# Two of 17 slots cut to 384 columns, two more gathers a chunk, ranks scanned from half marks, and the filling moved

### What is the reference?

```python
x = x + gnn(adj, layernorm(x));  x = x + ffn(layernorm(x))

# gnn: the first 25 neighbours (lowest index) of each node, maximum over their features
scores = where(adj != 0, -arange(N), -inf);  vals, idx = top_k(scores, 25)
agg = where(valid, X[idx], -inf).max(axis=2)
agg = where(degree <= 25, maximum(agg, 0), agg)
out = relu(concat([X, agg], -1) @ W + b)
# ffn: top 2 of 16 experts, softmax shares
dispatch = top-2 probabilities, normalised
out = sum_e dispatch[e] * ((silu(x @ w1[e]) * (x @ w2[e])) @ w3[e])
```

### What does the change do?

`XG = 2`: for the last tile of each chunk (`XT`) ten neighbours are gathered instead of eight, and slots 0 and 1 cover only the other three tiles (384 of 512 columns). VectorE writes marks of 0.5 instead of 1; the scan adds the previous mark and the current one, so that a neighbour's count is its rank minus 0.5 and other places hold whole numbers, and the multiply with the marks is gone. The scan's second operand is a copy of the marks that ScalarE writes to PSUM. ScalarE makes five one-hots a chunk instead of six. The low parts are made before, not behind, the other work of their slot. The filling is issued at row load 27 instead of 32, ten transfers by SyncE and six by ScalarE instead of twelve and four, and the last routing steps come a tile sooner. At the end VectorE computes the last shares, waits until all expert rows are stored, and only then combines the two quads before the last graph.

```diff
-    ACT_SLOTS = (1, 4, 7, 10, 13, 16)
+    ACT_SLOTS = (1, 5, 8, 11, 14)
-    COUNT_AT, FIND_AT, ROWS_AT = (0, 2, 5, 10), (1, 3, 7, 11), 12
-    REDUCED, FIRST_REDUCED = (4, 9, 12, 15), (8, 11, 13, 16)
+    COUNT_AT, MARKS_AT, FIND_AT, ROWS_AT = (0, 2, 5, 8), (0, 3, 6, 9), (2, 4, 7, 10), 11
+    REDUCED, FIRST_REDUCED = (4, 9, 13, 16), (8, 11, 13, 16)
-    FILL_ACT = range(NE - 4, NE)
+    FILL_SP, FILL_ACT = range(10), range(10, NE)
...
+        def drawn(i):
+            return SG + XG if i == XT else SG
+        def columns(s):
+            return SHORT if s < XG else CH
+        def blocks_of(v, s):
+            return v.rearrange("p (j c) -> p j c", c=CH)[:, :, 0:columns(s)]
...
-        ... PICK_AT, RANKP_AT, RANKD_AT, SEND_AT, MAP_AT = ... (9, 10), 12, 12, 12, 14
+        ... PICK_AT, RANKP_AT, RANKD_AT, SEND_AT, MAP_AT = ... (8, 9), 11, 11, 11, 14
+        FILLING = UN + SEND_AT
...
                 if j == SAFE:
-                    for e in range(NE):
-                        if e not in FILL_ACT:
-                            fill_up(sp, e)
                     sp.wait_ge(s_filled, NE * 16)
...
+                if j == FILLING:
+                    for e in FILL_SP:
+                        fill_up(sp, e)
...
+                for c in range(drawn(i) - SG):
+                    pool.indirect_dma_start(
+                        out=near_x[:, c, :], out_offset=None, in_=feat[:, :],
+                        in_offset=bass.IndirectOffsetOnAxis(ap=nb_row[:, h, CT, c:c + 1].bitcast(u32), axis=0))\
                         .then_inc(s_near[i], 16)
...
+            def copy_marks(k, i):
+                act.wait_ge(s_member, CT * k + i + 1)
+                act.wait_ge(s_running, CT * k + i)
+                act.activation(marks_ps[:, :], marks[:, i % 2, 2:N + 2], ACT.Copy).then_inc(s_copied, 1)
...
-                dve.tensor_scalar(member[:, i, :], adj_in[:, i, :], 0.0, None, ALU.not_equal).then_inc(s_member, 1)
+                dve.tensor_scalar(marks[:, i % 2, 2:N + 2], adj_in[:, i, :], 0.0, 0.5, ALU.not_equal, ALU.mult).then_inc(s_member, 1)
...
-                dve.tensor_tensor_scan(running[:, i, :], member[:, i, :], nought.broadcast_to([P, N]), 0.0, ALU.add, ALU.max)\
+                dve.tensor_tensor_scan(running[:, i, :], marks[:, i % 2, 1:N + 1],
+                                       marks[:, i % 2, 2:N + 2] if first else marks_ps[:, :], 0.0, ALU.add, ALU.add)\
                     .then_inc(s_running, 1)
-            def rank_members(k, i):
-                dve.wait_ge(s_running, CT * k + i + 1)
-                dve.tensor_tensor(member[:, i, :], member[:, i, :], running[:, i, :], ALU.mult).then_inc(s_ranked, 1)
...
+                if i == XT:
+                    last = dve.max_index(found[:, CT, :], wanted_x[:, :], running[:, i, :])
...
+                if i == XT:
+                    dve.tensor_tensor(halves[:, 0:XG, :], halves[:, 0:XG, :], near_x[:, :, :], ALU.max).then_inc(s_half, 1)
...
+                have = SHORT if s <= XG else CH
+                if s == XG:
+                    dve.tensor_copy(agg[:, h, SHORT:CH], bank[ring(h, s)][:, SHORT:CH])
+                dve.tensor_tensor(agg[:, h, 0:have], bank[ring(h, s)][:, 0:have], agg[:, h, 0:have], ALU.max).then_inc(s_max, 1)
...
+            shares(TILES - NB, TILES, 1)
+            for u in range(UN):
+                dve.wait_ge(s_yst[u], 16 * (B + 1))
             for q in range(QUADS - 4, QUADS - 2):
                 combine(q, 0)
                 combine(q, 1)
-            shares(TILES - NB, TILES, 1)
...
-                        last = pe.matmul(bank[r][:, :], xparts[:, h, j, part_, :], onehot[:, r, j * CH:(j + 1) * CH],
+                        last = pe.matmul(bank[r][:, 0:columns(s)], xparts[:, h, j, part_, :], onehot[:, r, j * CH:j * CH + columns(s)],
```

More of the change, by code:

```diff
@@ L38, in build @@
     S = NEIGH - SG
+    XG = 2
+    XT = CT - 1
+    SHORT = CH - P
     NRING = 5
     AHEAD = 3
-    ACT_SLOTS = (1, 4, 7, 10, 13, 16)
+    ACT_SLOTS = (1, 5, 8, 11, 14)
     assert 0 not in ACT_SLOTS
     ACT_N, DVE_N = len(ACT_SLOTS), S - len(ACT_SLOTS)
-    COUNT_AT, FIND_AT, ROWS_AT = (0, 2, 5, 10), (1, 3, 7, 11), 12
-    REDUCED, FIRST_REDUCED = (4, 9, 12, 15), (8, 11, 13, 16)
+    COUNT_AT, MARKS_AT, FIND_AT, ROWS_AT = (0, 2, 5, 8), (0, 3, 6, 9), (2, 4, 7, 10), 11
+    REDUCED, FIRST_REDUCED = (4, 9, 13, 16), (8, 11, 13, 16)
     MERGE_AT, GNN_AT = 3, 6
@@ L57, in build @@
     assert SCALE * np.sqrt(C - 1) < 65504 and HALVES == 2 and SG == 8
-    assert len(ACT_SLOTS) * 2 < S and CT == 4 and ACT_SLOTS[0] < AHEAD < ACT_SLOTS[1]
+    assert XG <= SG // 4 and XG < S and len(ACT_SLOTS) * 2 < S and CT == 4 and ACT_SLOTS[0] < AHEAD < ACT_SLOTS[1]
     BIG = 3.0e38
@@ L99, in build @@
         shared = sb("shared", [P, 4, NB * CH], f16)
-        member = shared[:, 0, :].rearrange("p (t n) -> p t n", t=CT)
-        running = shared[:, 1, :].rearrange("p (t n) -> p t n", t=CT)
-        rank_t = (shared[:, 2, :], sb("rank_t", [P, NB * CH], f16)[:, :])
+        running = shared[:, 0, :].rearrange("p (t n) -> p t n", t=CT)
+        rank_t = (shared[:, 1, :], sb("rank_t", [P, NB * CH], f16)[:, :])
+        marks = shared[:, 2:4, :].rearrange("p r f -> p (r f)")[:, 0:2 * (N + 2)].rearrange("p (r n) -> p r n", r=2)
         wanted = sb("wanted", [P, SG], f16)
-        found = sb("found", [P, CT, SG], u32)
-        valid = sb("valid", [P, CT, SG], f32)
+        wanted_x = sb("wanted_x", [P, SG], f16)
+        found = sb("found", [P, CT + 1, SG], u32)
+        valid = sb("valid", [P, CT + 1, SG], f32)
         floor = sb("floor", [P, 2, CT], f32)
-        nb_row = sb("nb_row", [P, 2, CT, SG], i32)
+        nb_row = sb("nb_row", [P, 2, CT + 1, SG], i32)
         feat_end = sb("feat_end", [P, 1], f32)
         near = sb("near", [P, CT, SG, C], f32)
+        near_x = sb("near_x", [P, XG, C], f32)
         halves = sb("halves", [P, SG // 2, C], f32)
@@ L214, in build @@
         bank = [ctx.enter_context(nc.psum_tensor(f"slot{i}", [P, CH], f32)) for i in range(NRING)]
-        rk_ps = [ctx.enter_context(nc.psum_tensor(f"rk_ps{i}", [P, CH], f32)) for i in range(2)]
+        marks_ps = ctx.enter_context(nc.psum_tensor("marks_ps", [P, N], f32))
+        rk_ps = [marks_ps[:, i * CH:(i + 1) * CH] for i in range(2)]
         fin_ps = ctx.enter_context(nc.psum_tensor("fin_ps", [P, CH], f32))
         y_ps = rk_ps
-        nought = rk_ps[0][:, 0:1]
         s_w = sem("weights_loaded")
@@ L228, in build @@
         s_member = sem("member_done")
+        s_copied = sem("marks_copied")
         s_running = sem("running_count_done")
-        s_ranked = sem("ranks_done")
-        s_nought = sem("nought_ready")
+        s_wanted = sem("wanted_ranks_ready")
         s_top = sem("top_chain")
@@ L330, in gathered @@
         def gathered(b, h):
-            return SG * (2 * b + h + 1)
+            return 2 * b + h + 1
+        def drawn(i):
[4 more added lines that the diff above has]
+            return v.rearrange("p (j c) -> p j c", c=CH)[:, :, 0:columns(s)]
         QUADS = TILES // QT
@@ L339, in build @@
         NEAR_AT, MERGED_AT, PRODUCT_AT, X1_AT, STATS_AT, VAR_AT, RSTD_AT, APPLY_AT = 0, 0, 1, 1, 2, 3, 4, 4
-        TURN_AT, LOGITP_AT, LOGITD_AT, PICK_AT, RANKP_AT, RANKD_AT, SEND_AT, MAP_AT = 6, 7, 8, (9, 10), 12, 12, 12, 14
-        N_CONST = 17
+        TURN_AT, LOGITP_AT, LOGITD_AT, PICK_AT, RANKP_AT, RANKD_AT, SEND_AT, MAP_AT = 6, 7, 8, (8, 9), 11, 11, 11, 14
+        FILLING = UN + SEND_AT
+        N_CONST = 18
         LAST = (B - 1) * NB
@@ L392, in turn @@
             def turn(k, h, i):
-                sp.wait_ge(s_ranked, CT * k + i + 1)
+                sp.wait_ge(s_running, CT * k + i + 1)
                 sp.nop(nofuse=True)
@@ L400, in turn @@
                     sp.nop(nofuse=True)
-                sp.dma_start_transpose(rank_t[h].rearrange("p (j c) -> p j c", j=NB)[:, :, i * P:(i + 1) * P], member[:, i, :])\
+                sp.dma_start_transpose(rank_t[h].rearrange("p (j c) -> p j c", j=NB)[:, :, i * P:(i + 1) * P], running[:, i, :])\
                     .then_inc(s_turned[i], 16)
@@ L445, in _ @@
             sp.wait_ge(s_top, NCHUNK)
+            sp.wait_ge(s_running, CT * NCHUNK)
             for i in range(CT):
@@ L529, in _ @@
                                         pattern=[[1, P]], channel_multiplier=-1))
-            iota(slot_bias[:, :], [[-1, S]], -(SG + 1), 0)
+            iota(slot_bias[:, :], [[-2, S]], -(2 * SG + 1), 0)
             iota(wanted[:, :], [[1, SG]], 1, 0)
+            iota(wanted_x[:, :], [[1, SG]], SG + 1, 0)
             done(pool.memset(one[:, :], 1.0))
@@ L554, in gather @@
                         in_offset=bass.IndirectOffsetOnAxis(ap=nb_row[:, h, i, c:c + 1].bitcast(u32), axis=0))\
+                        .then_inc(s_near[i], 16)
+                for c in range(drawn(i) - SG):
+                    pool.indirect_dma_start(
+                        out=near_x[:, c, :], out_offset=None, in_=feat[:, :],
```

(71 more changed lines are left out.)

### What does the profiler show before the change?

One profiled execution on the slowest core, in us unless ns is written; L12 is line 12 of the kernel. 1 busy time (PEld: TensorE's weight loads), 2 busy tenths in 40 slices (PEclk: granted clock), 3 DMA queues, 4 the chain that ended last, 5 costly groups with the idle time before them and its releaser, 6 DMA issues.

```text
span 1298.0 us, 24421 instructions
## 1 busy us (share of the span) xinstructions
PE 1231.6 (95%) x6928; PEld 708.4 (55%) x6928; DVE 1088.6 (84%) x2096; ACT 956.3 (74%) x1028; POOL 899.9 (69%) x806
## 2 busy tenths in 40 slices
PE   1999999999999999999999999999999987899994
PEld 0444444445444544445444544444445477899994
DVE  7989898989898989898989898889888766457876
ACT  2797978798869886987789688968897654455553
POOL 1777566776787578767876778577768667566665
PEclk9999999999999999999999999999999999899997
DMA  8635333444344424433433343334243423335754
GB/s 231 144 85 128 84 100 82 124 107 95 90 109 111 110 72 120 118 94 80 135 95 91 94 124 93 91 94 122 61 119 115 122 73 89 90 94 174 202 166 147
DMA packets 172995, 145.12 MB, mean 112 GB/s; under 512 B 85218, under 2 KB 151140, under 8 KB 172900
## 3 DMA queue, kind: packets, MB, share of 16 engines
q1 hardware_dynamic: 137984, 87.67, 26.3%
q0 software_dynamic: 25088, 51.50, 14.0%
q10 hardware_dynamic: 9828, 4.94, 1.4%
HBM read 97.80 MB, written 29.44 MB: 98 GB/s over the span
## 4 chain that ended last, share of the span: by engine, by line
PE 58%; DVE 17%; issue 13%; ACT 4%; POOL 3%; DMA 2%; DVEq 1%; SPq 1%; POOLq 0%; ACTq 0%
PE slot L1289 41%; PE slot L1388 9%; DVE onehot L877 5%; PE rk_ps L1397 4%; DVE agg L887 3%; ACT onehot L624 2%; POOL dispatched L563 2%; DVE shared L779 1%; ACT xs L638 1%; POOL near L552 1%; DVE shared L791 1%; PE slot L1372 1%; DVE stats L841 1%; DVE shared L786 1%; PE fin_ps L1312 1%
## 5 line engine op out<-in xcount | busy, mean ns | idle before, releaser
L1289 PE MATMUL slot<-onehot,xparts 128*128 128x512 f16 x4352 | 956.2, 380 | 29.7 <-DVE onehot L877 27.7
L552 POOL DMA_INDIRECT near<-feat,nb_row x512 | 595.4, 1163 | 260.2 <-issue 155.6
L1289 PEld LDWEIGHTS slot<-onehot,xparts 128*128 128x128 f16 x4352 | 425.0, 98 | 528.4 <-issue 36.7
L624 ACT ACTIVATE onehot<-onehot,one 128x2048 f16<-128x2048 f16 x190 | 368.8, 1989 | 0.0
L616 ACT ACTIVATE onehot<-rank_t,slot_bias 128x2048 f16<-128x2048 f16 x96 | 186.7, 1992 | 94.3 <-PE slot L1289 94.3
L887 DVE TENSOR_TENSOR agg<-slot,agg 128x512 f32<-128x512 f32 x256 | 174.7, 682 | 61.0 <-PE slot L1289 56.6
L616 ACT ACTIVATE onehot<-shared,slot_bias 128x2048 f16<-128x2048 f16 x94 | 182.6, 1991 | 49.6 <-PE slot L1289 41.0
L600 POOL DMA_INDIRECT pair_rows<-onehot x144 | 146.9, 1020 | 76.0 <-issue 58.0
L563 POOL DMA_INDIRECT dispatched<-pay,pos_i x128 | 152.7, 1193 | 49.5 <-issue 38.1
L1388 PE MATMUL slot<-onehot,xs 128*128 128x128 f32 x1152 | 156.7, 279 | 6.7 <-DVE xs L1101 5.8
L786 DVE TENSOR_TENSOR_SCAN shared<-shared,rk_ps 128x1024 f16<-128x1024 f16 x64 | 146.3, 2287 | 2.2
(11 more groups left out here) (151 smaller groups left out, 792.0 us busy)
## 6 DMA issues: line engine op xcount, KB each, us to landing
adj_in<-in_adj SPq DMA_DIRECT2D x64, 512.0 KB, 4.3
onehot<-dispatched SPq DMA_DIRECT2D x144, 64.5 KB, 2.1
near<-feat,nb_row POOLq DMA_INDIRECT x512, 2.6
near<-pair_rows SPq DMA_DIRECT2D x14, 512.0 KB, 4.3
xin<-in_x SPq DMA_DIRECT2D x8, 512.0 KB
feat<-xs SPq DMA_DIRECT2D x8, 512.0 KB, 4.1
shared<-in_L_ffn_w SPq DMA_DIRECT2D x2, 2048.0 KB
out<-onehot ACTq DMA_DIRECT2D x14, 256.0 KB, 2.6
```

The lines of the kernel that those rows point to most:

```text
L552: pool.indirect_dma_start(out=near[:, i, c, :], out_offset=None, in_=feat[:, :], in_offset=bass.IndirectOffsetOnAxis(ap=nb_row[:, h, i, c: ...
L624: last = act.activation(part, part, ACT.Relu, bias=one[:, 0:1], scale=-1.0)
L1289: last = pe.matmul(bank[r][:, :], xparts[:, h, j, part_, :], onehot[:, r, j * CH:(j + 1) * CH], start=(j == 0 and part_ == 0), stop=(j == ...
```

### How long did it take before?

| what | value |
|---|---|
| median of 3 runs | 1300.32 us (1298.69 to 1300.98) |
| profiled execution, its time / its span | 1299.81 us / 1298.0 us |
| TensorE busy, share of span | 1231.6 us, 95% |
| VectorE busy | 1088.6 us, 84% |
| ScalarE busy | 956.3 us, 74% |
| GpSimd busy | 899.9 us, 69% |
| slot products (L1289) | 4,352 matmuls, 956.2 us |
| gathers (L552) | 512, 595.4 us busy, 260.2 us idle before |

### What was predicted before the run?

TensorE was taken as the limit while the chunks run. From 1300.3 us it took 20 (28 for narrower slots, 8 given back for GpSimd), 9 for the filling and 3 for start and end: 1268 us, range 1250 to 1288.

### Did it help?

New time over old: 0.9772, so faster.

The kernel after takes 1271.09 us (median of 5 runs, 1268.52 to 1272.07) against 1300.59 us before (5 runs): ratio 0.9772, 95% interval 0.9759 to 0.9785. The profiled execution spans 1269.5 us, 28.5 us less than before. The forecast was 1268 us.

The account below looks back on a forecast made before the run.

Parts of the forecast that it names:

- the narrower slots: Chunks: two of 17 slots cut to 384 columns save TensorE 1.75 us a chunk, 28 us in 16 chunks.
- GpSimd as the place where 8 us are lost: Chunks: four more gathers per pair use up GpSimd's slack, late gathers hold VectorE and TensorE; 8 of 28 us given back.
- the filling: Expert stage: ten transfers issued five tiles earlier save about 9 us of TensorE's 10.7 us stand for rows.
- the end: End of the kernel: the change gives perhaps 1 us.
- The start: Start of the kernel: three multiplies leave the chain, saving 2 us.
- The way to the other side: Chunks: scans some 1.4 us slower each, 5.5 us a chunk, make VectorE the limit, about 1315 us; slower 0.09.

### Why was the prediction right, and which of its steps were wrong?

The kernel became faster because TensorE, the limit while the chunks run, has less to do there, and because the filling no longer holds up its rows. Of the 28.5 us by which the span fell, the 16 chunks gave 19.1, the expert stage 7.3 and the start 2.1.

**Right: the narrower slots carry the gain.** The step was: 32 matmuls a chunk lose a quarter, 1.75 us, because TensorE is the limit. In the 14 steady chunks the gain is 1.66 us each, 23.3 us in all, of which the first and the last chunk lose 4.1 again. With the slots wide again and all else kept, a chunk takes 63.19 us, against 61.68 after and 63.34 before: 1.51 us are the columns. A small part goes into a new wait: TensorE comes to the transposition of the gathered neighbours' maxima before ScalarE's copy of the transposed features is ready, 2.7 us in six chunks.

**Wrong: GpSimd as the place where 8 us are lost.** The step was that four more gathers in a pair of chunks use up GpSimd's slack, so that late gathers hold VectorE and TensorE. The first half holds: in 640 us of steady chunks it waits for no neighbour row numbers, where it waited 49.4 us before. The second does not: with the two added gathers taken out GpSimd idled 20 us again in that stretch, and the chunk time stayed (61.65 against 61.68 us). There a fully used engine cost nothing, since its results came before they were needed.

**The loss was as large as allowed for, but elsewhere.** The prediction gave back 8 us for GpSimd. Had the first and last chunk gained what the others did, the chunk stage would be 7.5 us shorter (1.96 + 1.66 in the first, 2.17 + 1.66 in the last). In the first, ScalarE's copy of the marks stands in its order ahead of its work for slot 5 and waits for VectorE, which writes the first marks only at 36.5 us, behind its searches. TensorE waits 2.2 us and then runs 3.4 us at the lower of its two clocks, 1.2 GHz. With that one copy moved behind the work for slot 5 the chunk fell by 3.9 us. In the last chunk TensorE waits 3.1 us for the payloads (the token features that are scattered); VectorE may prepare them only when GpSimd has signalled the end of the scatter before. The same place cost 0.9 us before. The working theory was that the added gathers make that scatter late; the run without them refutes it, with a wait of 3.0 us and the scatter's last issue ending 34.8 us into the chunk as with them (34.5 before). What moved is TensorE, which comes to that point 35.7 us into the chunk instead of 37.4; with the slots wide again the longest such wait was 0.7 us. The rest of that chunk's loss is the clock, 3.4 us at half speed after the wait.

**Right in kind, undersized: the filling.** The step was that TensorE's stand of 10.7 us for rows shrinks by 9, because SyncE issues fewer filling transfers between its row loads, and earlier. All of the stand went, and with it the stretch at half clock behind it that the prediction left out: row tiles 28 to 40 of the expert stage gained 13.2 us. With the filling alone put back the stand returned (10.8 us), those tiles took 30.57 us against 17.65, and the total rose by 9.6 us by the medians. The reason why all of it went is not in the prediction: at the new place SyncE has to wait for stores of expert rows anyhow, 13.3 us in the run with the filling back, and the ten transfers are issued in that time. At the old place the twelve came on top, and row load 32 went out 17 us behind load 31, against 1.3 us now.

**Wrong in sign: the end, and a cost left out.** The end was to give 1 us and cost 2.2. The wait for all stored rows does shorten GpSimd's last transfer (its queue's stretch in the closing chain is 1.09 us instead of 3.36), but it delays the combining of two quads (groups of four token tiles), ScalarE's stores of them, and the last loads that ScalarE issues behind these stores. With the old order the queue's stretch was 3.36 us again, and yet the end took 21.03 us instead of 23.54. The expert stage's opening also lost 2.6 us, which the prediction had no term for. The last chunk's last reduction of gathered neighbours now stands in slot 16, and TensorE's wait for the routing steps behind it is new (1.7 us). It is there with the slots wide again and without the added gathers too, so neither makes it; the placing was not tried by itself, and the cause stays open.

**The start** gave 2.1 us of the 2 forecast. **The way to the other side**, a slower scan, did not occur: 2,277 ns against 2,287 before, with 1,024 real values in PSUM. The Trainium skill's page "DVE: opcode table, instruction layouts, handler registers and perf-mode slots" (section "Datapath and trigger behaviour") says that the scan runs at half throughput because each result is led back to an earlier stage. The trace agrees in so far as the search over the same 1,024 elements takes 1,219 ns, about half.

So the forecast of 1268 us against 1271.09 was close because errors cancelled: the allowance for GpSimd was wrong in cause and nearly right in size, and the filling's extra 4 us paid for part of the 7 us that the rest of the expert stage took beyond the forecast. That the total came so near was luck; that TensorE's work in the steady chunks sets the gain was not.

### What carries over to other kernels?

An engine with no slack left is a limit only if someone waits for its results; ask for the wait, not for the busy share, and test it by giving the engine slack. When a schedule is tuned for the steady loop, price the first and last passes separately: there a producer starts late or a consumer asks sooner, and one in-order instruction that waits holds everything behind it. Before one engine is held back so that another may finish, see what is issued behind the held work. A train of transfers is best put where the engine that issues it has to wait anyway.

### What did the runs show of the hardware?

A stand of TensorE was followed by half clock in some runs and not in others. After the stand of about 11 us it fell in both kernels that had it, for 13.7 us before and for 10.2 us with the filling back, part of which lies in the stand itself. After the wait of 3.0 to 3.1 us in the last chunk the clock fell for 3.4 us in two kernels and stayed at full speed in two others, although the instructions around the wait were nearly the same. The two with the fall also had a wait of 2.2 us and a fall of 3.4 us in their first chunk; without the added gathers that wait was 1.4 us, and no fall followed. What decides this was not found by these runs. The Trainium skill's page "TensorE: Matmul & The Clock Gate" (section "Part 1: The HAM clock gate") says that the unit which watches TensorE runs freely, not in step with the kernel; by that the same wait can fall into its cycle well or badly. The four traces agree with it and cannot show it. One thing does not look like chance from one execution to the next: the mean granted clock was 0.991 or 0.992 in all five executions of the kernel after and 0.993 or 0.994 in all four with the copy later. Each fall of 3.4 us costs about 1.7 us, which the last chunk shows: 66.30 us with it, 64.53 and 64.48 without.
